# Five of 128 stores issued as a DMA of 120 rows and a DMA of 8 rows

## The diff under test

Numbering all stores in order of issue, those with number 12, 37, 62, 87 and 112 are issued as two DMAs, rows 0 to 119 and rows 120 to 127 of the same chunk. Both add 16 to the chunk's semaphore, and the values that the writers and the end of the kernel wait for are counted anew by `landed`.

```diff
--- before.py
+++ after.py
@@ -21,6 +21,12 @@
 X_BATCH = 4
 X_ROW = (F + 1) * D
 HEAD = 17
+
+
+
+APART = 25
+FIRST_APART = 12
+ROWS_APART = (0, 120, ROWS)
 W_GROUPS = (0, 2, 5, 9, 13, 17, 21, 26, FILLS)
 
 
@@ -72,6 +78,19 @@
     return out
 
 
+def store_rows(tile, c):
+
+    apart = (tile * STORES + c) % APART == FIRST_APART
+    cuts = ROWS_APART if apart else (0, ROWS)
+    return list(zip(cuts, cuts[1:]))
+
+
+def landed(r, uses):
+
+    places = [divmod(r + use * RING, STORES) for use in range(uses)]
+    return 16 * sum(len(store_rows(tile, c)) for tile, c in places)
+
+
 def parts_for(tile, fill):
 
     last_entry = max(LEFT[lo] + (lo // BANK_PAIRS % 2 == 0)
@@ -146,7 +165,9 @@
                 by_vector = PLACE["products", tile, max(n for n in range(last + 1) if n not in TO_SCALAR)]
                 sp.wait_ge(freed[by_vector % SLOTS], by_vector // SLOTS + 1)
                 sp.wait_ge(multiplied, tile * len(TO_SCALAR) + sum(n <= last for n in TO_SCALAR))
-                sp.dma_start(y[tile, c, :, :], in_ring(c * CHUNK, (c + 1) * CHUNK)).then_inc(stored[c % RING], 16)
+                for lo, hi in store_rows(tile, c):
+                    sp.dma_start(y[tile, c, lo:hi, :],
+                                 in_ring(c * CHUNK, (c + 1) * CHUNK)[lo:hi, :]).then_inc(stored[c % RING], 16)
 
             sp.dma_start(x_sb[:, 0, D:(HEAD + 1) * D], x[0, :, 0:HEAD * D]).then_inc(x_head_loaded, 16)
             load_w(0)
@@ -163,7 +184,7 @@
                     for later in range(tile + 1 - X_BATCH + X_BUFS, min(tile + 1 + X_BUFS, TILES)):
                         load_x(later)
             for r in range(RING):
-                sp.wait_ge(stored[r], 16 * TILES * STORES // RING)
+                sp.wait_ge(stored[r], landed(r, TILES * STORES // RING))
 
         @block.tensor
         def _(pe):
@@ -227,7 +248,7 @@
                 use = (tile * STORES + c) // RING
                 if use > 0 and (tile, c) not in waited:
                     waited.add((tile, c))
-                    engine.wait_ge(stored[c % RING], 16 * use)
+                    engine.wait_ge(stored[c % RING], landed(c % RING, use))
 
         @block.scalar
         def _(act):
```

## What the kernel has to compute

```python
def reference(r_inputs, L0_rec_W):          # (2048, 32, 64), (496, 64, 64), fp32
    idx_i, idx_j = np.triu_indices(32, k=1)
    vi = r_inputs[:, idx_i, :]
    vj = r_inputs[:, idx_j, :]
    vidots = jnp.einsum('bpd,pde->bpe', vi, W)
    return vidots * vj                      # (2048, 496, 64), fp32
```

## Where the time went without the edit

| | |
|---|---|
| time, median of 3 (lowest, highest) | 693.25 us (692.79, 693.66) |
| profiled execution: time / span | 693.93 us / 691.9 us |
| granted TensorE clock, mean | 0.955 |
| DMA packets, bytes | 22,077, 285.57 MB |
| DMA mean rate | 413 GB/s |
| busy: PE / VectorE / GpSimd / ScalarE | 79% / 68% / 40% / 26% |

### Profiler output for the unedited kernel

How to read it: one execution, slowest core, us unless ns; L and a number is a source line. 1 busy time by engine, 2 the same in 40 slices (tenths; PEclk the granted TensorE clock), 3 DMA queues, 4 the chain that set the end, 5 groups by cost and what they waited for, 6 DMA issues and landing times.

```text
span 691.9 us, 9909 instructions
## 1 busy us (share of the span) xinstructions
PE 545.6 (79%) x3904; PEld 340.0 (49%) x3904; DVE 472.8 (68%) x816; ACT 178.7 (26%) x192; POOL 274.2 (40%) x183
## 2 busy tenths in 40 slices
PE   5709888888874888888884788888888888888880
PEld 3506555555542555554552555555554554555540
DVE  2418777777764778677773677778677777778671
ACT  3202322323221223222321222323222323232210
POOL 1404543444441444444442435344444434344540
PEclk9858999999997999999999899999999999999995
DMA  8999999999999999999999999999999999999995
GB/s 346 422 433 426 430 429 428 430 429 428 430 406 425 429 422 423 417 416 413 413 403 413 400 423 425 414 416 421 414 400 412 422 416 412 418 405 424 413 414 248
DMA packets 22077, 285.57 MB, mean 413 GB/s; under 512 B 2448, under 2 KB 2448, under 8 KB 2960
## 3 DMA queue, kind: packets, MB, share of 16 engines
q1 hardware_dynamic: 22032, 284.96, 97.9%
HBM read 24.90 MB, written 260.05 MB: 412 GB/s over the span
## 4 chain that ended last, share of the span: by engine, by line
DMA 58%; DVE 18%; PE 14%; issue 6%; POOL 1%; ACT 1%; DVEq 0%; ACTq 0%; SPq 0%
DMA y<-ring 57%; DVE ring L265 18%; PE psum L191 13%; POOL ring L282 1%; DMA x_sb<-x 1%; ACT ring L248 0%; PE psum L176 0%; DVEq L230 0%; ACT L240 0%; ACT x_t L240 0%; DVEq L86 0%; DVEq L223 0%; ACTq L230 0%; SPq L148 0%; ACTq L223 0%
## 5 line engine op out<-in xcount | busy, mean ns | idle before, releaser
L265 DVE TENSOR_TENSOR ring<-psum,x_sb 128x256 f32<-128x256 f32 (+15 forms) x816 | 472.8, 649 | 205.1 <-PE psum L191 106.9
L191 PE MATMUL psum<-w_sb,x_t 64*128 64x512 f32 (+7 forms) x2880 | 501.6, 484 | 106.7 <-DVE ring L265 100.2
L282 POOL TENSOR_TENSOR ring<-ring,x_sb 128x1024 f32<-128x1024 f32 (+5 forms) x176 | 273.0, 1567 | 397.7 <-ACT ring L248 397.7
L191 PEld LDWEIGHTS psum<-w_sb,x_t 64*128 64x128 f32 x2880 | 300.9, 189 | 260.6 <-DVE ring L265 179.5
L248 ACT COPY ring<-psum 128x1024 f32<-128x1024 f32 x112 | 113.4, 1013 | 446.6 <-PE psum L191 440.2
L240 ACT COPY x_t<-psum 128x768 f32<-128x768 f32 (+1 forms) x79 | 67.4, 853 | 37.9 <-PE psum L176 37.9
L176 PEld LDWEIGHTS psum<-ident,x_sb 64*128 64x128 f32 x1024 | 40.8, 141 | 72.8 <-DVE ring L265 61.8
L176 PE MATMUL psum<-ident,x_sb 64*128 64x64 f32 x1024 | 49.7, 232 | 21.3 <-DVE ring L265 9.9
L240 ACT ACT_TABLE_LOAD x1 | 1.3, 1283 | 6.5 <-PE psum L176 6.5
L272 POOL MEMSET x_sb<- 128x512 f32 x1 | 0.5, 531 | 0.0
L271 POOL MEMSET ident<- 128x128 f32 x1 | 0.2, 205 | 0.3 <-POOLq L297 0.3
## 6 DMA issues: line engine op xcount, KB each, us to landing
y<-ring SPq DMA_DIRECT2D x128, 1984.0 KB, 13.3
x_sb<-x SPq DMA_DIRECT2D x15, 1024.0 KB, 20.8
w_sb<-w SPq DMA_DIRECT2D x4, 1024.0 KB, 12.4
w_sb<-w SPq DMA_DIRECT2D x2, 1280.0 KB, 20.1
w_sb<-w SPq DMA_DIRECT2D x1, 768.0 KB, 7.7
x_sb<-x SPq DMA_DIRECT2D x1, 544.0 KB, 4.4
w_sb<-w SPq DMA_DIRECT2D x1, 512.0 KB, 5.6
x_sb<-x SPq DMA_DIRECT2D x1, 480.0 KB, 6.3
```

The source lines that it names most:

```text
L191: product = nc.tensor.matmul(in_psum(slot, lo, hi), x_t[rows, LEFT[lo] + 1 - h, :], w_sb[rows, col:col + (hi - lo) * D], start=True, stop= ...
L265: last = nc.vector.tensor_tensor(in_ring(lo, hi), in_psum(n % SLOTS, lo, hi), right_factors(tile, lo, hi), ALU.mult)
L282: last = nc.gpsimd.tensor_tensor(in_ring(lo, hi), in_ring(lo, hi), right_factors(tile, lo, hi), ALU.mult)
```

## Measured

New time over old: 1.0434, so slower.

| | before | after |
|---|---|---|
| time, median (lowest to highest) | 693.45 us (692.79 to 693.66) | 723.12 us (721.01 to 726.41) |
| profiled execution: time / span | 693.93 / 691.9 us | 724.81 / 722.8 us |
| DMA packets | 22,077 | 22,112 |
| DMA mean rate | 413 GB/s | 395 GB/s |

The ratio is 1.0434, with a 95% interval of 1.0387 to 1.0481: the change made the kernel about 30 us slower. The forecast was 677 us, between 669 and 690.

A forecast was written before the change was run, and what follows sets the result against it. The prediction took the DMA engines to bound the kernel, one about 6 us late. From 693.25 us it took 16: 21 gained, up to 3 lost to extra rows, net about 18, less 2 for other dips; 677 us, between 669 and 690.

The forecast's parts named there:

- everything else would cost 3 us at most: Against the gain: up to 3 us of extra rows, one row more per divided store on each of eight engines.
- The bound: Where the change acts, DMA engines bound the kernel: waits 57% stores, queue 97.9% of 16 engines' span, one engine 6 us behind.
- The extra issues: Five more store issues of 0.33 us, on a queue that mostly waits, were put off the path.
- a row takes 0.59 us whatever DMA it is in: In the divided stores: an engine moves 26.8 GB/s, so a row of 15,872 bytes takes 0.59 us.
- the skipped engine is the late one: In the 120-row DMAs: fifteen engines take 8 rows each; the skipped last was taken for the late one, without proof.
- The number of engines: At each divided store: fifteen engines for 120 rows and eight for 8 rows, the largest divisor up to 16.
- the relief of 23.7 us: Over the five divided stores the late engine is spared 5 x 8 rows, 23.7 us.
- the 21 us that were to be gained: 15 us from a rate up from about 415 to 429 GB/s over 190 to 660 us, plus the 6 us tail closing.
- The named rival: Late engine among the eight taking an extra row: no relief, 3 us more, 696 us; slower overall was given 0.13.

## Review

### Why the prediction was wrong

The forecast was a gain of 16 us, to 677 us: a late DMA engine would be skipped by the DMAs of 120 rows, and everything else would cost 3 us at most.

**Main cause.** The change made the kernel 29.7 us slower (723.12 against 693.45 us), because a DMA of 120 rows crowds its transfer: while it is under way many rows take about twice as long as while whole stores of 128 rows run alone. With only the DMA of 120 rows in the five stores (8 rows left out) the kernel took 714.37 us, 20.8 us more than the 693.56 us before and the larger part of the loss. In the trace 360 rows of 15,872 bytes then took 1.1 us or more, 262 of them 1.1 to 1.3 us, against 18 before, when nearly all took 0.59 us. 344 of the 360 began between the issue and the end of one of the five cut stores. The engines stayed busy (share 1.00) while the rate fell from 429 to 333 GB/s in the window of the first divided store. In the kernel with the whole change it fell to 305.

**The bound was read rightly.** The prediction said that the stores' DMA engines bound the kernel and that one engine is some 6 us late. Each whole store raises its chunk's semaphore in sixteen steps, and the times of these increments bear it out: before, the last engine is 0.0 to 0.1 us behind at stores 3 to 7, falls back by about 0.2 us with every store, and stays near 5 to 6 us. A chunk then takes 4.91 us in place of 4.7 us. The extra issues were forecast to be free, and they are: with each of the five stores in two DMAs of all 128 rows, half of the bytes each, the kernel took 693.88 us.

**Step that failed: a row takes 0.59 us whatever DMA it is in.** The sum took 0.59 us from full stores of 128 rows and used it for the DMAs of 120 and of 8 rows, so the crowding stood in it at nothing. No row of the trace before showed such a DMA. Around each divided store three chunks took 20.4 to 22.4 us in place of 14.7 to 15.3 us; over the five stores that adds up to 30.8 us, which is the whole difference of the two spans (30.9 us).

**What the longer rows depend on.** It is not the number of DMAs (the run above). It is not fewer engines or unequal work alone: with rows 0 to 63 and 64 to 127 in two DMAs, sixteen engines at work in each, the kernel took 707.51 us (306 rows at 1.1 us or more, 197 of them 1.1 to 1.3), and with rows 0 to 111 and 112 to 127 it took 709.26 us. With even and odd rows in two DMAs, just as many rows and engines as the halves but spread over the full height of SBUF, it took 693.62 us, no change. So it depends on which rows go together. Whether their place in SBUF, where they are read, or in y, where they are written, decides is not separated: both change with the choice of rows. The Trainium skill, "SBUF — State Buffer", section "Door 1: The DMA port swizzle", has 16 ports of 8 partitions, of which a half of the height reaches eight; the doubled rows of the halves and the free even and odd rows agree with it. By the same map 112 and 120 rows reach all sixteen ports, so the number of ports reached does not explain what they cost. That pairs of engines meet at one port in the DMA of 120 rows is inferred from the doubled time of its rows. Which engine read which row is not in the records and stays open, and the plain rule of consecutive runs for each engine was not borne out by the even and odd rows.

**Step that failed: the skipped engine is the late one.** The number of engines was as forecast. The packets under 512 bytes rose by 35, seven for each divided store: 15 + 8 completions in place of 16, fifteen engines for 120 rows and eight for 8 rows. The Trainium skill, "DMA: Bandwidth & Descriptors", section on why a DMA increments its semaphore by 16, has the largest divisor up to 16, here 15 and 8; the packets agree. But the late engine took part in both. With the DMA of 120 rows alone the last increment of the third and fourth cut store still came 5.5 and 5.8 us behind the one before it, which a skipped engine could not do. With the 8 rows sent a second time behind whole stores the last two came 0.62 us apart, one row, 2.4 us behind all others at the third of them. So the relief of 23.7 us went to an engine that had time to spare, and the 21 us that were to be gained never came. The assumption was named as unproven and yet carried the whole gain.

**The named rival was half right.** The strongest way to the other side was that the late engine is among the eight and gets 3 us more, 696 us. With the DMA of 8 rows alone the kernel took 695.84 us. The late engine is among the eight, and 2.3 us is what the DMA of 8 rows costs. Missing from it was the crowding, which is about ten times larger.

**What stays open.** The two parts alone cost 20.8 and 2.3 us, together 23.1 us, and the change 29.7 us. The runs of the part with 120 rows spread from 711.06 to 719.12 us, so some of the 6.6 us may be spread. The rest may be the two DMAs crowding each other, which no run separates. Why 120 or 112 neighbouring rows crowd is open as well.

### What to carry to other kernels

The row time of a store of all 128 rows did not hold for stores of 64, 112 or 120 neighbouring rows: when a DMA-bound kernel's transfer is cut by rows, measure the cut piece alone first. Where a store has to be cut, cut the bytes of each row, or take every second row; both cost nothing here, while 64 + 64, 112 + 16 and 120 + 8 neighbouring rows in five of 128 stores cost 2.0%, 2.3% and 4.3%. A tail in which one DMA engine works alone shows that an engine is late, not which; the increments of a chunk with unequal shares tell whether it is among those that got them.

### What the runs showed of the hardware

- The lateness of the one engine is not constant. In the kernel before, the last engine lagged 0.01 to 0.05 us at stores 3 to 7 and lost about 0.2 us with each store only from then on. With rows 0 to 63 and 64 to 127 of five stores in DMAs of their own it stayed 0.0 to 3.0 us behind from store 50 on, and the rate over 400 to 490 us was 427 GB/s in place of 418. What sets it was not tried.
- A DMA on fewer than sixteen engines adds part of its count at once: at divided store 62, issued from 363.8 us on, two of the 25 additions to the semaphore came at 364.3 and 364.7 us, the next at 370.3 and the last at 383.1 us. With rows 0 to 63 and 64 to 127 (16 engines each) there were 32 additions, the first 7.7 us after the issue. So a count short of the full one is no sign that data has landed.
- With 8 neighbouring rows sent in a DMA behind each of five whole stores, single rows of 15,872 bytes took up to 4.38 us where 0.59 us is usual, and the time rose by 0.36% only. That most of the delay fell on engines that were ahead would explain it, but was not shown.
